# Layer 0's feed-forward part of the next sequence moved into layer 1 of this one, in a two-layer transformer kernel on one core

### What is the reference?

```python
# x: (4, 512, 128) float32
xn = layernorm(x)
s = attn0(xn)          # softmax(q k' + q rel') v, mixed with a "global" part elu(q)+1 through M, z
g = silu(ffn0(xn))     # 8 experts, top 2 by a router, + 1 shared: (h*sigmoid(h) * u) @ w3
x = x + s * g
xn = layernorm(x)
s = attn1(xn)          # causal; q, k are amplitude * (cos, sin) of a phase
g = silu(ffn1(xn))     # 8 experts, top 2, + 1 shared
x = x + s * g
```

### What was edited?

The loop over sequences is unrolled, both barriers and all clearing of semaphores between sequences go, and each semaphore is waited for at a count that grows with the sequence. All 18 FFN steps of the next sequence's layer 0 leave its setup and its score loop: 8 run in slots 33 to 40 of this sequence's layer 0 loop (its drain), 10 in the transfer stretch of layer 1, with buffers of their own (FB, GA, XT0). The first sequence runs its 18 steps before its scores; the last has no successor. The next sequence's query/key projections follow the 10 steps, its splits run in slots 1, 3 and 5 of layer 1's scores, its keys and QR are loaded by halves of the heads as layer 1's second pass releases them. Except in the last sequence all eight experts of layer 1 run beside layer 1's scores, one every six slots. The closing part of layer 1 is put before and into slots 0 and 1 of the next score loop.

```diff
-FFN_BEFORE = 10
+TAIL_AT = {33 + s: s for s in range(8)}
+TAIL_STEPS = len(TAIL_AT)
-EXPERT_AT = {3: (2, 6, 9, 11), 4: (10, 14, 17, 19), 5: (20, 24, 27, 29), 6: (29, 33, 36, 38), 7: (45, 46, 47, 48)}
-WINDOW = 3
+def window(b):
+    return 2 if b == B - 1 else 0
+def expert_at(b):
+    if b == B - 1:
+        return {2: (1, 3, 5, 6), 3: (5, 8, 10, 11), 4: (12, 15, 17, 18), 5: (20, 24, 27, 29), 6: (29, 33, 36, 38), 7: (45, 46, 47, 48)}
+    return {e: (1 + 6 * e, 4 + 6 * e, 6 + 6 * e, 7 + 6 * e) for e in range(E)}
+SPLIT_AT = (1, 3, 5)
...
+            def load_half(c, t):                                   # SyncE
+                if c:
+                    sp.wait_ge(s2_ps, due(s2_ps, c - 1, 24 * (t + 1)))
+                sp.wait_ge(dk_out[t], due(dk_out[t], c))
+                for two in range(2):
+                    r = two * SLOTS * HD
+                    sp.dma_start(KS[r:r + SLOTS * HD, t, :, :],
+                                 d_k[t, :, :, two * 8:two * 8 + 8, :].rearrange("c d a s -> (c d) a s")).then_inc(ks_in[t], 16)
+                sp.wait_ge(de_out, due(de_out, c))
+                sp.dma_start(QR[0:ROWS, 8 * t:8 * t + 8, :], d_e[:, :, :, 8 * t:8 * t + 8, :].rearrange("t c d h s -> (t c d) h s")
+                             ).then_inc(qr_in[t], 16)
...
-                    spread(2 + half_)
...
+                for e in range(2, 4):
+                    spread(e)
+                if not last:
+                    setup_out(b + 1)
+                    load_queries(b + 1)
                 for e in range(4, E):
                     spread(e)
...
+                if not last:
+                    load_half(b + 1, 0)
+                    load_half(b + 1, 1)
...
+            def ffn_one(c, s):                                     # TensorE
+                ffn_hidden(c, s)
                 ffn_gate(s)
+                if s >= 2 and s % 2 == 0:
+                    ffn_out(c, s // 2 - 1)
...
+            for s in range(FFN_STEPS):
+                if s == 2:
+                    pe.wait_ge(s_wb, 16)
+                ffn_one(0, s)
+            ffn_out(0, E)
+            for b in range(B):
+                more = b < B - 1
+                if b:
+                    last_of_layer1(b - 1, 0)
+                    pe.wait_ge(qr_zero, due(qr_zero, b - 1))
...
+                pe.wait_ge(qbd_in, due(qbd_in, b))
+                pe.wait_ge(ks_in[0], due(ks_in[0], b))
+                for t in range(2):
+                    pe.wait_ge(qr_in[t], due(qr_in[t], b))
                 for i in range(NSLOT0):
                     if i < SLOTS0:
-                        score_tile(i)
-                    else:
-                        ffn_piece(i, False)
-                    ffn_piece(i, True)
+                        score_tile(b, i)
+                    if b and i < 2:
+                        last_of_layer1(b - 1, i + 1)
...
+                    if more and i in TAIL_AT:
+                        ffn_one(b + 1, TAIL_AT[i])
...
-                ffn1_shared_out()
-                expert1_in(0)
-                for e in range(1, WINDOW):
-                    expert1_in(e)
-                    expert1_out(e - 1)
-                expert1_out(WINDOW - 1)
+                ffn1_shared_out(b)
+                if more:
+                    for s in range(TAIL_STEPS, FFN_STEPS):
+                        ffn_one(b + 1, s)
+                    ffn_out(b + 1, E)
+                    project(b + 1)
...
-                end_sequence(pe, b)
```

More of the change, by code:

```diff
@@ L208, in program, with rests_of, qeo_of @@
         F3 = region(0, 3 * S).rearrange("p (a s) -> p a s", a=3)
[L209 to L212, removed]
+        PARTS = region(3 * S, 9 * S // 2, BF16).rearrange("p (a c s) -> p a c s", a=3, c=3)
+        QMIN = region(15 * S // 2, S)
+        QMAX = region(17 * S // 2, S)
+        SG = region(24 * S, S)
+        def rests_of(b):
+            v = FB[:, 0:3 * S] if b else region(10 * S, 3 * S)
+            return v.rearrange("p (a s) -> p a s", a=3)
+        def qeo_of(b):
+            v = FB[:, 3 * S:6 * S].bitcast(BF16) if b else region(13 * S, 3 * S, BF16)
+            return v.rearrange("p (a c s) -> p a c s", a=2, c=3)
         NAB, EX, U1, C1, LNU, TP, ATP, SQ, RT = (region(2 * S * i, 2 * S).rearrange("p (t s) -> p t s", t=2) for i in range(9))
@@ L288, in program @@
[L288 to L294, removed]
+        x_in, x_raw, out_done = (sem(n, 16) for n in ("x_in", "x_kept_in", "out_written"))
@@ L299, in program @@
+        wb_in0, wb_in1, wb_in2, wb_in3 = (sem(f"expert_spread{i}", 32) for i in range(4))
         wb_in = (wb_in0, wb_in1, wb_in2, wb_in3)
[L300 to L303, removed]
@@ L311, in program @@
[L311 to L325, removed]
+        xs_r, y_c, y_add, he_r, c3_r, c3m_r, sig1_r = (
+            sem(n, E) for n in ("xs", "expert_term", "y_added", "hidden1", "gate1_rows", "gate1_masked", "sigmoid1"))
@@ L330, in _, with setup_out @@
         def _(sp):
-            sp.sem_inc(out_done, 16)
-            sp.dma_start(XN[:, :, :], x[0:S, :].rearrange("(t p) d -> p t d", p=P)).then_inc(x_first, 16)
+            def setup_out(c):
+                sp.wait_ge(parts_ready, due(parts_ready, c))
+                for first, n in Q_RUNS:
+                    sp.dma_start(d_q[first:first + n].rearrange("c d h s -> (d h) c s"), PARTS[:, 0, 0:n, :]).then_inc(dq_out, 16)
+                for t in range(2):
+                    if t:
+                        sp.wait_ge(kparts_ready, due(kparts_ready, c))
+                    for first, n, part in K_RUNS:
+                        sp.dma_start(d_k[t, first:first + n].rearrange("c d h s -> (d h) c s"),
+                                     PARTS[:, 1 + t, part:part + 1, :].to_broadcast([P, n, S])).then_inc(dk_out[t], 16)
+                sp.wait_ge(qeo_ready, due(qeo_ready, c))
+                for two in range(2):
+                    for first, n in Q_RUNS:
+                        sp.dma_start(d_e[two, first:first + n].rearrange("c d h s -> (d h) c s"), qeo_of(c)[:, two, 0:n, :]
+                                     ).then_inc(de_out, 16)
@@ new lines, in load_queries @@
+            def load_queries(c):
+                sp.wait_ge(dq_out, due(dq_out, c))
+                if c:
+                    sp.wait_ge(sc_ps, due(sc_ps, c - 1))
+                for two in range(2):
+                    r = two * SLOTS * HD
+                    sp.dma_start(QBD[r:r + SLOTS * HD, two, :, :],
+                                 d_q[:, :, two * 8:two * 8 + 8, :].rearrange("c d a s -> (c d) a s")).then_inc(qbd_in, 16)
+            def load_half(c, t):
+                if c:
+                    sp.wait_ge(s2_ps, due(s2_ps, c - 1, 24 * (t + 1)))
+                sp.wait_ge(dk_out[t], due(dk_out[t], c))
+                for two in range(2):
+                    r = two * SLOTS * HD
+                    sp.dma_start(KS[r:r + SLOTS * HD, t, :, :],
[3 more added lines that the diff above has]
+                             ).then_inc(qr_in[t], 16)
@@ L345, in _ @@
             sp.dma_start(WC[:, :], wc).then_inc(s_wc, 16)
[L346 to L363, removed]
-                sp.wait_ge(dq_out, 16 * 3)
-                for two in range(2):
-                    r = two * SLOTS * HD
-                    sp.dma_start(QBD[r:r + SLOTS * HD, two, :, :],
-                                 d_q[:, :, two * 8:two * 8 + 8, :].rearrange("c d a s -> (c d) a s")).then_inc(qk_in, 16)
-                for t in range(2):
-                    sp.wait_ge(dk_out[t], 16 * 3)
-                    for two in range(2):
-                        r = two * SLOTS * HD
-                        sp.dma_start(KS[r:r + SLOTS * HD, t, :, :],
-                                     d_k[t, :, :, two * 8:two * 8 + 8, :].rearrange("c d a s -> (c d) a s")).then_inc(qk_in, 16)
-                sp.wait_ge(de_out, 16 * 6)
-                sp.dma_start(QR[0:ROWS, :, :], d_e.rearrange("t c d h s -> (t c d) h s")).then_inc(rel_in, 16)
@@ L475, in _ @@
+            for b in range(B):
+                last = b == B - 1
                 for u in range(NU):
-                    pool.wait_ge(mb_in[u % 2], 16 * (u // 2 + 1))
+                    pool.wait_ge(mb_in[u % 2], due(mb_in[u % 2], b, 16 * (u // 2 + 1)))
                     for kb in range(T - 1):
                         tile = region((T * u + kb) % RING * TILE, TILE)
-                        pool.wait_ge(red_done, T * u + kb + 1)
+                        pool.wait_ge(red_done, due(red_done, b, T * u + kb + 1))
@@ L480, in _ @@
                         nc.gpsimd.tensor_tensor(tile, tile, MB[:, u % 2, :], ALU.subtract).then_inc(sub_pool, 1)
+                    if u == 0:
+                        pool.wait_ge(gn_ready, due(gn_ready, b))
+                        nc.gpsimd.tensor_tensor(G[:, :, :], G[:, :, :], GBV[:, None, :].to_broadcast([P, T, D]), ALU.add
+                                                ).then_inc(g_ready, 1)
+                    if u == U_RSTD and not last:
```

(197 more changed lines are left out.)

1068 lines of the change are left out of this document (558 added, 510 removed).

### Where does the old version spend its time?

The page is one execution under the profiler, slowest core; times in us unless marked ns, Lnnn a source line. Parts: engine busy times, 40 slices in busy tenths (PEclk is TensorE's granted clock), DMA queues, the critical chain, the costliest instruction groups (busy, mean ns, idle before and its releaser), DMA issues.

```text
span 1209.2 us, 28389 instructions
## 1 busy us (share of the span) xinstructions
PE 874.9 (72%) x11812; PEld 552.1 (46%) x11836; DVE 735.7 (61%) x1391; ACT 578.7 (48%) x942; POOL 430.9 (36%) x255
## 2 busy tenths in 40 slices
PE   3889854578679986457859998536786889753777
PEld 1567732234357764123436776312343677621333
DVE  7767757283367784637337777553734677754562
ACT  1257736126326773523632676541362377643144
POOL 6226630341314662043230566005223065600522
PEclk9889977699889997779989999777997999976899
DMA  4911102900091110470027111055004611107400
GB/s 178 297 58 39 56 19 69 289 2 3 19 252 38 56 55 1 139 218 2 3 80 191 55 39 55 1 188 170 2 3 140 132 56 56 38 0 229 128 4 10
DMA packets 50382, 101.88 MB, mean 84 GB/s; under 512 B 6104, under 2 KB 38504, under 8 KB 46776
## 3 DMA queue, kind: packets, MB, share of 16 engines
q1 hardware_dynamic: 50256, 100.05, 27.5%
HBM read 70.16 MB, written 29.87 MB: 83 GB/s over the span
## 4 chain that ended last, share of the span: by engine, by line
PE 35%; DVE 23%; issue 16%; ACT 10%; DMA 7%; POOL 5%; SPq 5%; DVEq 0%; POOLq 0%; ACTq 0%
DMA QR<-d_e 6%; DVE M L1396 4%; PE PS L609 4%; PE PS L566 3%; PE PS L749 3%; ACT RG L1033 3%; DVE R L1247 3%; PE PS L602 2%; POOL RG L480 2%; PE PS L703 2%; PE PS L681 2%; PE PS L636 2%; ACT RG L939 2%; PE PS L687 2%; PE PS L548 2%
## 5 line engine op out<-in xcount | busy, mean ns | idle before, releaser
L480 POOL TENSOR_TENSOR RG<-RG,MB 128x1024 f32<-128x1024 f32 x96 | 225.0, 2373 | 236.5 <-DMA MB<-d_m 200.6
L1247 DVE TRANSPOSE_TENSOR_REDUCE R<-RG 128x32 f32<-128x1024 f32 x128 | 157.4, 1239 | 71.1 <-ACT RG L939 68.6
L939 ACT ACTIVATE RG<-PS 128x512 f32<-128x512 f32 x256 | 147.0, 600 | 82.1 <-PE PS L609 73.2
L901 ACT ACTIVATE RG<-RG 128x1024 f32<-128x1024 f32 x128 | 133.9, 1056 | 7.0 <-POOL RG L480 6.9
L1396 DVE TENSOR_REDUCE M<-PS 128x1 f32<-128x512 f32 (+3 forms) x176 | 104.7, 636 | 45.9 <-PE PS L705 44.9
L987 ACT ACTIVATE TH<-PS,hb 128x512 f32<-128x512 f32 x32 | 22.0, 687 | 207.8 <-PE PS L682 207.5
L1033 ACT ACTIVATE RG<-PS 128x384 f32<-128x384 f32 (+1 forms) x192 | 89.6, 540 | 38.4 <-PE PS L735 37.4
L636 PE MATMUL PS<-RG,VP 128*32 128x64 f32 x4096 | 86.6, 228 | 27.1 <-ACT RG L901 27.1
L602 PE MATMUL PS<-QBD,KS 128*128 128x64 bf16 x2048 | 98.5, 196 | 10.4 <-DMA QR<-d_e 8.3
L609 PE MATMUL PS<-QR,ET 128*128 128x32 bf16 x2560 | 104.8, 194 | 0.0
L602 PEld LDWEIGHTS PS<-QBD,KS 128*128 128x128 bf16 x2048 | 84.0, 100 | 37.7 <-issue 27.5
(11 more groups left out here) (241 smaller groups left out, 1583.3 us busy)
## 6 DMA issues: line engine op xcount, KB each, us to landing
MB<-d_m SPq DMA_DIRECT2D x32, 512.0 KB, 3.8
MB<-d_w SPq DMA_DIRECT2D x16, 512.0 KB, 4.9
RG<-d_w SPq DMA_DIRECT2D x16, 512.0 KB, 13.6
d_c<-RG SPq DMA_DIRECT2D x28, 256.0 KB, 4.5
KS<-d_k SPq DMA_DIRECT2D x16, 384.0 KB, 9.5
QR<-d_e SPq DMA_DIRECT2D x4, 1536.0 KB, 17.7
KS<-d_c SPq DMA_DIRECT2D x8, 768.0 KB, 8.6
QR<-d_c SPq DMA_DIRECT2D x8, 768.0 KB, 9.2
```

The costliest lines, as they stand in the source:

```text
L480: nc.gpsimd.tensor_tensor(tile, tile, MB[:, u % 2, :], ALU.subtract).then_inc(sub_pool, 1)
L901: A(tile, tile, ACT.Exp, scale=1.0 / sqrt(HD)).then_inc(p_ready, 1)
L939: A(tile[:, :, g * NQ:(g + 1) * NQ], bank(B_S + n % NSB).rearrange("p (h q) -> p h q", h=H), ACT.Copy).then_inc(sc_copied, 1)
L1247: V.tensor_reduce(R1[:, kb, :], tile.rearrange("p (a c) -> p a c", c=32), AX.X, ALU.max, apply_transpose=True).then_inc(red_done, 1)
```

### How long did it take before?

| what | us |
|---|---|
| median of three runs (lowest, highest) | 1213.64 (1212.79, 1214.66) |
| the profiled execution, its span | 1210.99, 1209.2 |
| TensorE matmul busy | 874.9 (72%) |
| VectorE busy | 735.7 (61%) |
| ScalarE busy | 578.7 (48%) |
| GpSimd busy | 430.9 (36%) |
| wait of scores for QR<-d_e, on the chain that ended last | 6% of the span |

### What did the forecast say?

It took the kernel, where changed, to be bound by chains between engines and two DRAM trips. Minus 27 us at each of three boundaries, minus 13 (last sequence) and plus 12 (first) gave minus 82: 1135 us, range 1085 to 1185.

### What happened to the run time?

The kernel now needs 4.6% more time.

The kernel became slower: 1268.67 us median (1263.75 to 1276.57) against 1213.82, a ratio of 1.0458 with a 95% interval of 1.0396 to 1.0521. The profiled execution took 1263.75 us, its span 1262.0 (before 1209.2).

The account below looks back on a forecast made before the run.

Parts of the forecast that it names:

- 42 us saved per boundary: Between one sequence's end and the next one's scores: nearly all of the 46.8 us leaves the path, saving 42 us at each boundary.
- Ten steps in the transfer stretch, plus 9: Layer 1's transfer stretch: ten FFN steps with last output and projections take about 36 us where it has 27, plus 9.
- Three more experts and the splits, plus 9: Beside layer 1's scores: three more experts and the query/key splits add 9 us, by estimate.
- In layer 0's loop and drain, minus 3: Layer 0: eight steps, 23 us of TensorE, leave the loop but come back in the drain, minus 3 us in all.
- The last sequence minus 13: Last sequence's layer 0 loop: it loses its steps altogether, saving 13 us.
- The first plus 12: Before the first sequence's scores: eight more steps, 23 us against 11.7 of TensorE's slack, add 12 us.
- predicted minus 82: Whole kernel: the sum of minus 81 for three boundaries, minus 13 for the last sequence and plus 12 for the first.
- The low clock: TensorE stays slow: 18 steps, 2.5 us more each, three boundaries, 135 us, time about 1270; slower overall had chance 0.06.

### Why was the prediction wrong?

The prediction was 1135 us, range 1085 to 1185; the kernel took 1268.67.

The main cause: the feed-forward steps of layer 0 were moved out of places where taking them away gains nothing into places where they cost about 2.2 us each (89.5 us for 40 of them, below). In the kernel before, leaving out 16 of the 18 steps of every sequence gained no time (1224.83 us against 1211.64 for that kernel in the same comparison). In the changed kernel, leaving out the ten steps of the transfer stretch (keys and queries of layer 1 on their way through DRAM) brought the time from 1268.67 to 1174.17 us: 67.0 us came back in the three transfers and 22.5 ahead of the first scores. Leaving out the eight of the drain (the end of layer 0's score pipeline) brought it to 1202.63: 44.1 us in the three drains and 23.2 ahead of the first scores. The three boundaries had saved 124.8 us. The steps in the transfers and drains, 67.0 and 44.1 us, and the 17.4 that the first scores came later took all of that; the routing, put into the score loops (22.3 us), and three more experts beside layer 1's scores (34.0 us) made the loss. Each was measured by itself; together they come to 184.8 us, 7 more than the 124.8 saved and the 52.8 lost, so they do not add up exactly.

- "42 us saved per boundary" was right: 41.5, 41.0 and 42.4 us.
- "Ten steps in the transfer stretch, plus 9": close for the stretch up to layer 1's first scores, 36.0 to 47.4 us, or 11.4, and the step was 2.95 us as said. What it missed is what the stretch could have been: with the three experts gone from it, and without the steps, the scores start 21.9 us after the routing weights go out, when the load lands. The steps themselves cost 21.1 to 24.4 us there.
- "Three more experts and the splits, plus 9" was mis-sized: the first of layer 1's two score passes grew by 10.9 us, the stretch between the maxima of the two passes by 9.8, so 20.7, not counting the 11.4 above. With five experts in place of eight the kernel took 1236.82 us; 19.9 us came back in three sequences between the two maxima and 14.1 before the first.
- "In layer 0's loop and drain, minus 3" failed most: the loops grew by 8.7 us and the drains by 13.8 in the mean of three sequences, 25 us off at each. The error was to read TensorE's 54.7 us of 61 as what sets the loop. The last sequence, whose loop lost its steps and received nothing, fell only from 76.3 to 73.0 us. What the loop received was not costed at all: with the routing left out, the loops took 75.5 to 78.5 us in place of 82.5 to 85.6, and the kernel 1239.04. And the drain had too little room: its TensorE work went from 14.6 to 29.2 us, the stretch from 26.0 to 37.0.
- "The last sequence minus 13" was about plus 1, for the same reason. "The first plus 12" was plus 17.4.

The misses are 76.5 us for loops and drains, 37.5 for layer 1's stretches, 14.2 for the last sequence, 5.4 for the first and 1.2 at the boundaries, 134.8 in all. With them the predicted minus 82 becomes the plus 52.8 by which the spans of the two profiled executions differ.

The low clock, named as the strongest way to the slower side with about 1270 us, gives almost the measured time, but the runs account for the loss without it. In the transfer a pair of products took 1.91 us at first, 1.22 next and 1.02 from the third pair of the steps on, where the granted clock was 1.00, that is the higher of the two levels (2.4 GHz); the stretch up to layer 1's scores was granted 0.84 against 0.64 before. The kernels without the ten or the eight steps had a lower mean clock (0.837 and 0.825 in the profiled executions) than the changed kernel (0.858), and were 94.5 and 66.0 us faster. In the score loop the clock did fall, from 1.00 to 0.82. One unused product per slot raised it to between 0.89 and 0.93, and the kernel took 1276.07 us, no less; a small price of the clock in those loops is not excluded. That the full price of a low clock was close to the loss was chance.

Three things stay open. In layer 1's first pass, some us are left beside the experts and the steps that the next sequence's splits on ScalarE and GpSimd may take; VectorE waited 4.25 us once for a mask that stood behind them on GpSimd. What sets the score loop, if not TensorE, is argued from these runs and not isolated: the trip of the maximum through DRAM is the candidate. And why the loop of the kernel before became longer without its steps is not known (last section).

### What carries over to other kernels?

Before moving work out of a stretch, find what it costs where it is: leave it out of the old kernel and time that. Here 16 steps, behind a DRAM trip and inside a loop that did not get shorter without them, were worth nothing, and taking the trip off the path took away the cover that ten of them ran under. An engine's busy share (54.7 of 61 us) does not say that the engine sets the stretch; a sequence that lacks the work is a ready control.

### What did the hardware show that was not expected?

VectorE's small operations with two operands in SBUF took 2.19, 2.28 and 2.04 us beside GpSimd's subtractions, each ending when one of the three subtractions of 2.32 us ended, against 0.19 us for the same operations once GpSimd was idle and in the kernel before; a reduction between them, with one operand, took 0.19 in the same time. The Trainium skill, "SBUF — State Buffer", section "Who interferes with whom", says that a VectorE instruction with two SBUF inputs contends with a GpSimd instruction that reads SBUF, and calls the contention an exclusive lock; the trace agrees, by these numbers. Operations with two SBUF operands make up the whole of the 40.8 us that VectorE was busier in the changed kernel: these three of the routing took 17.4 us more than in the kernel before, a 128x128 addition (L1535) 12.7 more (1.09 us in the mean against 0.29) and the subtraction of the maximum that VectorE itself does (L1508) 12.6 more (1.85 against 1.46). The last two were not followed one by one to a subtraction on GpSimd.

Taking work off TensorE did not make the kernel before faster, and made it a little slower. With 16 of 18 feed-forward steps fewer in every sequence it took 1.0074 of its time (1.0043 to 1.0105). Its mean granted clock was 0.79 to 0.80 against 0.88 to 0.90; in the one execution that was profiled, the longest of ten, the second loop took 79.4 us in place of 75.7, at 0.78 in place of 1.00. That the clock did this is not shown, and one measurement speaks against it: the changed kernel's last loop, without a step in it, had 0.86 and took 73.0 us, though that loop differs in more than its clock.
